# A graph layer on one core: transposing the count matrices by DMA, scaling the node values, and summing three rows at a time

## The chip, the core and the metric

The kernel runs on one core of a Trainium2 chip. The metric is the device time of one execution in microseconds (us). TensorE (PE in the profile) multiplies matrices, with a separate weight load (PEld) ahead of each matmul; VectorE (DVE), ScalarE (ACT) and GpSimd (POOL) are the elementwise engines; SyncE (SP) issues most of the DMA transfers.

## The reference

There are 6250 nodes with 256 features each, and 200,000 edges (src, dst), sorted by dst. A gated graph layer is followed by a mixture of eight small networks:

```python
edge_index = jnp.stack([src, dst])
x = x + gnn(layernorm(x), edge_index, W1, b1, W2, b2)
x = x + ffn(layernorm(x)[None], Wr, br, W1, b1, g1, be1, m1, v1, W2, b2, ..., Wo, bo)[0]

def gnn(x, edge_index, W1, b1, W2, b2):
    row, col = edge_index[0], edge_index[1]
    neigh = x[col]
    w = sigmoid(relu(neigh @ W1 + b1) @ W2 + b2)
    num = segment_sum(neigh * w, row); den = segment_sum(w, row)
    return where(den > 0, num / maximum(den, 1e-12), 0.0)
```

So each node's row, weighted by a gate that depends on that node alone, is added to the rows of the nodes that it has edges to. The second part (three dense layers for each of eight experts, weighted by a softmax) is not touched by the change.

## The kernel before

The 6250 nodes are 49 tiles of 128 rows, and two tiles make a pair; there are 25 pairs (NPAIR), the last of one tile only.

**First stage.** It normalises the rows, computes the gate of each node, and writes each node's gated values to a scratch tensor in memory as float16 in a high and a low part (2 x 258 columns, VW = 258). The gate is split into a power of two, `gate_p2`, and a rest; the values hold the rest only. For each tile, lists of the edges that leave its nodes are made.

**Second stage, the rounds.** There is one round for each pair b. The engines work on different pairs in the same round:

- VectorE makes one-hot tiles for pair b+2 (`hot`, L1326): 16 operations for `hot_lo` and 16 for `hot_hi`.
- TensorE multiplies them into counts (`count`, L882): 32 units of 4 matmuls. ScalarE copies each unit from PSUM to `counts` in bf16 (`take_counts`, L672), and it widens the lists for a later pair (`widen`, L679). `counts[par]` is 128 partitions by 98 rows of 128 elements, 49 rows for each of the two tiles.
- TensorE transposes the counts of pair b+1 against an identity (`transpose_counts`, L891), 98 transposes of 128 by 128 in 14 groups of 7. ScalarE takes each group from PSUM to `counts_t` and multiplies it by the tile's `gate_p2` column as it goes (`take_transposed`, L688).
- TensorE multiplies the transposed counts of pair b with the pair's values in `vring` (`sums`, L907): 49 output rows, each of 2 tiles x 2 parts = 4 matmuls with 258 columns. The rows go into PSUM in slots: seven groups (s) of seven rows, each group in slots of 2, 2, 2 and 1 rows (`SLOTS_OF`), 28 slots in a round. Slots alternate between two pairs of PSUM banks (4, 5 and 6, 7). VectorE adds each slot to `acc` (`take_sum`, L1339), which frees the banks (`sum_ps_free`); TensorE waits for that two slots later.
- SyncE loads the values of pair b+2 after the sums of round b (L441).

The order on each engine is written out by hand: on TensorE each slot of sums is followed by one or two count units and, after every other slot, by one group of transposes; on VectorE each slot is followed by one or two `hot` operations. Rounds 0 to 21 are in a hardware loop of two rounds (`rounds`, 11 passes); rounds 22, 23 and 24 are written out. Counts of pairs 0 and 1 and the transposes of pair 0 stand ahead of round 0. Rounds 23 and 24 make no counts; round 24 mixes its sums with the next stage's first steps on VectorE (`LAST_ORDER`). In rounds 23 and 24 SyncE also loads the rows of x again (`x_again`) and the expert weights (`w_stage`), which ScalarE and GpSimd split into two parts.

**Third stage.** The eight experts, in chunks of rows.

A separate slow path (`pool.If`, `dve.If`) is there for inputs that break the fast path's assumptions, chosen by `general`.

Of the kernel before, what the change touches and what calls it, by code (L numbers as in the profile page):

```python
# [4 lines left out]
P = 128  # L5
# [46 lines left out]
HS = 7  # L52
NS = NHI // HS
SLOTS_OF = ((0, 2), (2, 2), (4, 2), (6, 1))
NSL = len(SLOTS_OF)
SPR = NS * NSL
# [22 lines left out]
def program(nc, x, dst, edges, g_w1, g_b1, g_w2, g_b2, f_wr, f_br, f_w1, f_b1, f_g1, f_be1, f_m1, f_v1,  # L79
# [6 lines left out]
    with stack:  # L86
# [25 lines left out]
        flags = sb(stack, "flags", [P, 2], f32)  # L112
# [4 lines left out]
        p2_round = [sb(stack, f"p2_round{i}", [P, 2], f32) for i in range(2)]  # L117
# [170 lines left out]
        p2_ready = sem("p2_ready")  # L288
        cnt_ps = sem("cnt_ps")
        cnt_ps_free = sem("cnt_ps_free")  # L290
        tp_ps = sem("tp_ps")
        tp_ps_free = sem("tp_ps_free")
# [44 lines left out]


# [59 lines left out]
        def _(sp):  # L398
# [170 lines left out]
        def _(act):  # L569
# [97 lines left out]
            act.sem_inc(tp_ps_free, 2)  # L667
# [15 lines left out]
            def take_transposed(b, par, s, tile):  # L683

                if s == 0 and tile == 0:
                    act.wait_ge(p2_ready, b + 1)
                act.wait_ge(tp_ps, b * 2 * NS + 2 * s + tile + 1)
                act.activation(counts_t[par][tile][:, s * HS * P:(s + 1) * HS * P], psum[:, 2 + tile, :].bitcast(bf16)[:, 0:HS * P],  # L688
                               ACT.Copy, scale=p2_round[par][:, tile:tile + 1]).then_inc(tp_ps_free, 1)
# [6 lines left out]
            for slot in range(SPR):  # L696
                for u in units_of(slot):
                    take_counts(1, 1, u)
                if slot % 2 == 0:
                    take_transposed(0, 0, slot // NSL, slot % NSL // 2)  # L700

            def body(b, par, has_next, has_next2, tiles):
                for s in range(NS):
                    for k in range(NSL):
                        if has_next2:
                            for u in units_of(s * NSL + k):
                                take_counts(b + 2, par, u)
                        if s == 0 and k == 0 and (not isinstance(b, int) or b + 3 < NPAIR):
                            widen(b + 3, 1 - par)
                        if has_next and k % 2 == 0:  # L710
                            take_transposed(b + 1, 1 - par, s, k // 2)
# [13 lines left out]
            act.wait_ge(sum_ps, (NPAIR - 1) * SPR)  # L725
            round_weights(0)
# [67 lines left out]
        def _(pe):  # L794
# [67 lines left out]
            pe.matmul(psum[:, 7, 8:10], ones_sq[:, :], flags[:, :], start=True, stop=True).then_inc(general_total, 1)  # L862
# [23 lines left out]
            def transpose_counts(b, par, s, tile):  # L886
                if s == 0 and tile == 0:
                    pe.wait_ge(cnt_ps_free, (b + 1) * NU + 2)
                pe.wait_ge(tp_ps_free, b * 2 * NS + 2 * s + tile + 1)
                for r in range(HS):  # L890
                    last = pe.transpose(psum[:, 2 + tile, :].bitcast(bf16)[:, r * P:(r + 1) * P],  # L891
                                        counts[par][:, tile * NHI + s * HS + r, :], ident16[:, :])
                last.then_inc(tp_ps, 1)

            def sums(b, par, s, k, tiles):
                if k == 0:
                    pe.wait_ge(tp_ps_free, b * 2 * NS + 2 * s + 4)
                if s == 0 and k == 0:
                    pe.wait_ge(v_in[par], (b - par) * 8 + 16)
                slot = s * NSL + k  # L900
                pe.wait_ge(sum_ps_free, b * SPR + slot + 1)
                first, n = SLOTS_OF[k]
                for r in range(n):
                    hi = s * HS + first + r
                    for tile in range(tiles):
                        for half in range(2):
                            last = pe.matmul(psum[:, 4 + 2 * (slot % 2) + r, 0:VW], counts_t[par][tile][:, hi * P:(hi + 1) * P],  # L907
# [6 lines left out]
            for slot in range(SPR):  # L914
                for u in units_of(slot):
                    count(1, u)
                if slot % 2 == 0:
                    transpose_counts(0, 0, slot // NSL, slot % NSL // 2)

            def body(b, par, has_next, has_next2, tiles):  # L920
                for s in range(NS):
                    for k in range(NSL):
                        sums(b, par, s, k, tiles)
                        if has_next2:
                            for u in units_of(s * NSL + k):
                                count(b + 2, u)
                        if has_next and k % 2 == 0:
                            transpose_counts(b + 1, 1 - par, s, k // 2)
# [4 lines left out]
            pe.wait_ge(tp_ps_free, NPAIR * 2 * NS + 2)  # L933
# [112 lines left out]
        def _(dve):  # L1046
# [286 lines left out]
            def take_sum(b, s, k):  # L1333
                slot = s * NSL + k
                first, n = SLOTS_OF[k]
                rows = acc[:, s * HS + first:s * HS + first + n, :]
# [7 lines left out]
            take_p2(0, 0)  # L1344
# [8 lines left out]
            def residual(s):  # L1353
                t0 = s * HS
                dve.wait_ge(sum_ps_free, (NPAIR - 1) * SPR + (s + 1) * NSL + 2)
# [85 lines left out]
            def body(b, par, has_next, has_next2, tiles):  # L1441
                if not has_next:
                    for what, s in LAST_ORDER:
                        if what == "sum":
                            for k in range(NSL):
                                take_sum(b, s, k)
# [17 lines left out]
                for s in range(NS):  # L1464
                    for k in range(NSL):
                        take_sum(b, s, k)
                        if s == 0 and k == 0:
                            take_p2(b + 1, 1 - par)
                        slot = s * NSL + k
                        for op in range(HOT_OPS * NCG * slot // SPR, HOT_OPS * NCG * (slot + 1) // SPR):  # L1470
                            later, at = divmod(op + HOT_OPS * LEAD, HOT_OPS * NCG)
                            if not isinstance(b, int) or b + 2 + later < NPAIR:
                                hot(b + 2 + later, (par + later) % 2, at)
# [108 lines left out]
```

## Time and profile before

| | us |
|---|---|
| median of 3 runs | 2028.68 (2028.09 to 2031.71) |
| profiled execution, its time | 2026.84 |
| profiled execution, its span | 2025.2 |
| TensorE busy | 1815.4 (90%) |
| VectorE busy | 1507.8 (74%) |
| ScalarE busy | 1396.4 (69%) |
| GpSimd busy | 146.1 (7%) |

The span runs from the first to the last instruction; the time of the execution has 1.64 us more around it. Busy time is a mean over stages. First stage: from 0 to about 181 us. Lead-in of counts: to 227 us. Rounds 0 to 22: to about 1045 us; rounds 23 and 24: to about 1148 us; the experts: to the end. The mean granted clock of TensorE is 0.948 of full speed.

### The profile page before, as it was taken

Reading aid. Unit: us, or ns where it says so; the run is one execution under the profiler, and the core shown is the slowest. Engines: PE = TensorE matmul, PEld = TensorE weight load, DVE = VectorE, ACT = ScalarE, POOL = GpSimd, SP = SyncE. Lnnn points to the kernel's source line nnn. Section 1 sums busy time; section 2 is a strip of 40 time slices with the busy share of each in tenths; the row PEclk is TensorE's granted clock in tenths of the full one; section 3 lists DMA queues with packets and bytes.
Section 4 is the critical chain, followed back from the end, with each engine's and each line's share of the span. In section 5 each row is a group of like instructions: output and inputs, shape, how many; then the busy total and the mean of one; then the engine's idle time right before and its main releaser. Section 6 shows DMA issues by size and latency. Waiting matters only on the chain. (4 is left out here: it accounts for less than half of the span.)

```text
span 2025.2 us, 43537 instructions
## 1 busy us (share of the span) xinstructions
PE 1815.4 (90%) x16004; PEld 1608.0 (79%) x16004; DVE 1507.8 (74%) x3137; ACT 1396.4 (69%) x2320; POOL 146.1 (7%) x129
## 2 busy tenths in 40 slices
PE   0665899999999999999994599999999999999998
PEld 0543789889888988988983499988888888888887
DVE  5958889889889988988978767655555555555554
ACT  5646978778777877877872377766666666666664
POOL 4773000000000000000003100000000000000000
PEclk9775999999999999999996699999999999999999
DMA  6552000000000000000032200000000000000000
GB/s 209 160 179 65 2 13 7 8 12 7 13 7 13 7 7 13 7 13 7 10 105 78 76 9 1 9 9 11 11 1 12 11 1 11 11 12 1 11 11 11
DMA packets 46468, 58.82 MB, mean 29 GB/s; under 512 B 4215, under 2 KB 42159, under 8 KB 46284
## 3 DMA queue, kind: packets, MB, share of 16 engines
q1 hardware_dynamic: 40684, 39.59, 6.3%
q0 software_dynamic: 5600, 16.44, 2.6%
q8 instruction: 157, 2.57, 0.5%
q14 instruction: 27, 0.22, 0.0%
HBM read 43.10 MB, written 12.92 MB: 28 GB/s over the span
## 5 line engine op out<-in xcount | busy, mean ns | idle before, releaser
L907 PE MATMUL psum<-vring,counts_t 128*128 128x258 f16 x4802 | 664.3, 278 | 64.0 <-issue 34.4
L907 PEld LDWEIGHTS psum<-vring,counts_t 128*128 128x128 bf16 x4802 | 442.6, 99 | 129.8 <-issue 43.3
L1494 DVE TENSOR_TENSOR h_lo<-relu_out,h_hi 128x512 fp32r<-128x512 f32 (+1 forms) x416 | 274.1, 660 | 353.4 <-ACT h_hi L761 351.8
L759 ACT ACTIVATE relu_out<-psum,bn_cols 128x512 f32<-128x512 f32 (+1 forms) x416 | 315.0, 757 | 291.2 <-PE psum L991 283.5
L672 ACT ACTIVATE counts<-psum 128x392 bf16<-128x392 f32 x800 | 384.2, 497 | 176.4 <-PE psum L882 165.6
L1339 DVE TENSOR_TENSOR acc<-acc,psum 128x516 f32<-128x516 f32 (+1 forms) x700 | 431.7, 618 | 84.8 <-PE psum L907 81.2
L688 ACT ACTIVATE counts_t<-psum,p_round 128x896 bf16<-128x896 bf16 x350 | 352.5, 1007 | 14.9 <-PE psum L891 13.7
L761 ACT ACTIVATE h_hi<-psum,bn_cols 128x512 fp32r<-128x512 f32 (+1 forms) x416 | 312.4, 751 | 0.0
L882 PE MATMUL psum<-hot_hi,hot_lo 128*128 128x98 bf16 x3200 | 262.0, 210 | 16.0 <-ACT counts L672 11.2
L1326 DVE TENSOR_TENSOR hot_lo<-wide_lo,iota_lo 128x1024 bf16<-128x1024 bf16 x400 | 271.6, 683 | 2.9 <-PE psum L882 2.9
L882 PEld LDWEIGHTS psum<-hot_hi,hot_lo 128*128 128x128 bf16 x3200 | 216.2, 99 | 44.9 <-ACT counts L672 12.0
L1326 DVE TENSOR_TENSOR hot_hi<-wide_hi,iota_hi 128x800 bf16<-128x800 bf16 x400 | 217.6, 566 | 0.0
L891 PE MATMUL psum<-ident,counts 128*128 128x128 bf16 x2450 | 199.0, 222 | 1.3 <-ACT counts L672 0.2
L1505 DVE SCALAR_TENSOR_TENSOR acc<-psum,expert_w,acc 128x256 f32 (+1 forms) x392 | 163.5, 476 | 6.0 <-PE psum L1005 6.0
L1005 PE MATMUL psum<-w_hi,h_hi 128*128 128x256 f32 x784 | 157.4, 282 | 4.9 <-DVE h_lo L1494 4.9
L1005 PE MATMUL psum<-w_lo,h_hi 128*128 128x256 f32 x784 | 157.5, 283 | 0.0
L1005 PE MATMUL psum<-w_hi,h_lo 128*128 128x256 f32 x784 | 156.9, 282 | 0.0
L891 PEld LDWEIGHTS psum<-ident,counts 128*128 128x128 bf16 x2450 | 152.4, 99 | 3.8 <-issue 2.9
L1005 PEld LDWEIGHTS psum<-w_hi,h_hi 128*128 128x128 f32 x784 | 126.7, 189 | 14.5 <-DVE h_lo L1494 8.0
L991 PE MATMUL psum<-xt_hi,w_hi 128*128 128x512 f32 (+1 forms) x416 | 128.2, 390 | 0.6 <-issue 0.6
L991 PE MATMUL psum<-xt_hi,w_lo 128*128 128x512 f32 (+1 forms) x416 | 124.9, 382 | 0.0
L991 PE MATMUL psum<-xt_lo,w_hi 128*128 128x512 f32 (+1 forms) x416 | 124.6, 381 | 0.0
(163 smaller groups left out, 1941.8 us busy)
## 6 DMA issues: line engine op xcount, KB each, us to landing
values_scratch<-vs SPq DMA_DIRECT2D x7, 906.5 KB, 5.1
x_sb<-in_x_dram SPq DMA_DIRECT2D x7, 896.0 KB, 9.5
x_again<-in_x_dram SPq DMA_DIRECT2D x7, 896.0 KB, 5.2
vring<-values_scratch SPq DMA_DIRECT2D x24, 258.0 KB, 2.9
out_dram<-acc SPq DMA_DIRECT2D x10, 512.0 KB, 2.9
w_stage<-in_L_ffn_W_dram SPq DMA_DIRECT2D x4, 1024.0 KB, 11.2
w_stage<-in_L_ffn_Wo_dram SPq DMA_DIRECT2D x2, 1024.0 KB, 7.7
out_dram<-acc SPq DMA_DIRECT2D x3, 384.0 KB, 2.9
```

Of the source, the lines that this page charges most:

```text
L672: act.activation(counts[par][:, :, u * UC:(u + 1) * UC], src, ACT.Copy).then_inc(cnt_ps_free, 1)
L688: act.activation(counts_t[par][tile][:, s * HS * P:(s + 1) * HS * P], psum[:, 2 + tile, :].bitcast(bf16)[:, 0:HS * P], ACT.Copy, scale=p2_ ...
L759: act.activation(relu_out[layer][m][:, 0:n * P], psum[:, 2 * layer + m, 0:n * P], ACT.Relu, bias=shift, scale=scale)
L761: act.activation(h[0][:, m, 0:n * P], psum[:, 2 * layer + m, 0:n * P], ACT.Relu, bias=shift, scale=scale).then_inc(layer_read[layer], 1)
L882: last = pe.matmul(psum[:, u % 2, c * 2 * NHI:(c + 1) * 2 * NHI], hot_lo[g % RING][:, col, :], hot_hi[g % RING][:, col, 0:2 * NHI], start= ...
L891: last = pe.transpose(psum[:, 2 + tile, :].bitcast(bf16)[:, r * P:(r + 1) * P], counts[par][:, tile * NHI + s * HS + r, :], ident16[:, :])
L907: last = pe.matmul(psum[:, 4 + 2 * (slot % 2) + r, 0:VW], counts_t[par][tile][:, hi * P:(hi + 1) * P], vring[par][:, tile, half * VW:(half ...
L991: last = pe.matmul(psum[:, 2 * l + m, 0:n * P], w_split[l][w][:, e, k, m * P:(m + 1) * P], src[a][:, k, 0:n * P], start=(i == 0 and k == 0 ...
L1005: last = pe.matmul(psum[:, 4 + j // 2, (j % 2) * D:(j % 2 + 1) * D], h2[a][:, k, j * P:(j + 1) * P], w_split[2][w][:, e, k, :], start=(i = ...
L1326: last = dve.tensor_tensor(out_[g % RING][:, c0:c0 + n, :].rearrange("p c (m r) -> p c m r", r=SUB), src[par][:, g * CG + c0:g * CG + c0 + ...
L1339: dve.tensor_tensor(rows, rows, psum[:, bank:bank + n, 0:VW], ALU.add).then_inc(sum_ps_free, 1)
L1494: dve.tensor_tensor(h[1][:, m, 0:n * P], relu_out[l][m][:, 0:n * P], h[0][:, m, 0:n * P].bitcast(f32), ALU.subtract).then_inc(h_ready[l], 1)
```

## The change

The counts of a pair are transposed by two DMA transposes that SyncE issues, one for each tile, from `counts` to `counts_t` in SBUF, one round ahead. The transposes on TensorE and their copies on ScalarE go, and with them PSUM banks 2 and 3. The factor `gate_p2`, which those copies applied, is applied to the loaded values instead, by one operation on ScalarE for each tile (`scale_values`, in the middle of the round ahead). Slots of sums have three rows (`SUM_N`), 17 in a round (SPR; the last has one row), and alternate between banks 2 to 4 and 5 to 7. VectorE's small copy of `gate_p2` in each round goes. Seven small VectorE operations at the end of the first stage find out whether a `gate_p2` is under 2^-11 and, if one is, choose the slow path.

```diff
-SLOTS_OF = ((0, 2), (2, 2), (4, 2), (6, 1))
-NSL = len(SLOTS_OF)
-SPR = NS * NSL
+SUM_N = 3
+SPR = -(-NHI // SUM_N)
+MIN_P2 = 2.0 ** -11
...
+        def sum_rows(slot):
+            return slot * SUM_N, min(SUM_N, NHI - slot * SUM_N)
...
+            def turn_counts(b, par, tiles):
+                for tile in range(tiles):
+                    sp.dma_start_transpose(counts_t[par][tile][:, :].rearrange("c (j l) -> c j l", l=P),
+                                           counts[par][:, tile * NHI:(tile + 1) * NHI, :].rearrange("l j c -> l (j c)")).then_inc(turned[par], 16)
+
+            sp.wait_ge(cnt_ps_free, NU + 2)
+            turn_counts(0, 0, 2)
             def body(b, par, has_next, has_next2, tiles):
+                if has_next:
+                    sp.wait_ge(cnt_ps_free, (b + 2) * NU + 2)
+                    sp.sem_inc(turn_counted, 1)
+                    sp.wait_ge(sum_ps_free, b * SPR + 2)
+                    sp.sem_inc(turn_room, 1)
+                    turn_counts(b + 1, 1 - par, 2 if not isinstance(b, int) or b + 2 < NPAIR else NT - 2 * (NPAIR - 1))
                 if has_next2:
                     sp.wait_ge(sum_ps, SPR * (b + 1))
                     load_values(b + 2, par, ...)
...
             def take_counts(b, par, u):
+                if u == 0 and not (isinstance(b, int) and b < 2):
+                    act.wait_ge(turned[par], (b - par) * 16)
...
-            def take_transposed(b, par, s, tile):
...
+            def scale_values(b, par, tiles):
+                act.wait_ge(v_in[par], (b - par) * 8 + 16)
+                for tile in range(tiles):
+                    last = act.activation(vring[par][:, tile, :], vring[par][:, tile, :], ACT.Copy, scale=p2_fold[:, bass.ds(2 * b + tile, 1)])
+                last.then_inc(v_scaled, 1)
...
-            def transpose_counts(b, par, s, tile):
...
+            def sums(b, par, slot, tiles):
+                if slot == 0:
+                    pe.wait_ge(turned[par], (b - par) * 16 + 16 * tiles)
+                    pe.wait_ge(v_scaled, b + 1)
                 pe.wait_ge(sum_ps_free, b * SPR + slot + 1)
-                first, n = SLOTS_OF[k]
+                first, n = sum_rows(slot)
...
             for u in range(NU):
                 count(0, u)
-            for slot in range(SPR):
-                for u in units_of(slot):
-                    count(1, u)
-                if slot % 2 == 0:
-                    transpose_counts(0, 0, slot // NSL, slot % NSL // 2)
+            for u in range(NU):
+                count(1, u)
...
+            after(dve.tensor_reduce(out=too_small[:, :], in_=gate_p2[:, 0:NT], axis=AX.X, op=ALU.min))
+            settle()
+            after(dve.tensor_scalar(flags[:, 2:3], too_small[:, :], MIN_P2, None, ALU.is_lt))
+            settle()
             dve.tensor_reduce(out=flags[:, 1:2], in_=slot_ok[:, :, SLOT], axis=AX.X, op=ALU.max).then_inc(general_count, 1)
             dve.wait_ge(general_total, 1)
+            after(dve.tensor_scalar(too_small[:, :], psum[:, 7, 10:11], 1.0, None, ALU.min))
+            settle()
+            after(dve.tensor_tensor(unsorted[:, :], unsorted[:, :], too_small[:, :], ALU.max))
+            after(dve.tensor_scalar(too_small[:, :], too_small[:, :], -1.0, 1.0, ALU.mult, ALU.add))
+            settle()
+            after(dve.tensor_scalar(p2_fold[:, :], gate_p2[:, :], too_small[:, :], None, ALU.mult))
...
-                bank = 4 + 2 * (slot % 2)
+                bank = 2 + SUM_N * ((slot + par) % 2)
                 dve.tensor_tensor(rows, rows, psum[:, bank:bank + n, 0:VW], ALU.add).then_inc(sum_ps_free, 1)
-            def take_p2(b, par):
-                dve.tensor_copy(p2_round[par][:, :], gate_p2[:, bass.ds(2 * b, 2)]).then_inc(p2_ready, 1)
```

## Rows read from the trace of the kernel before

**Rows 1.** Busy time by stretch (length; each engine's busy time, instructions; granted clock; DMA share; GB/s).

```profile
228.00:1012.30 784.30, 748.79 (x9293) 676.46 (x9291) 725.10 (x1343) 619.23 (x1058) 0.00 (x0) 0.98 0.03 9
1045.30:1076.20 30.90, 29.71 (x301) 24.41 (x302) 19.71 (x33) 16.51 (x17) 0.45 (x1) 1.00 0.51 165
1076.20:1148.40 72.20, 25.72 (x114) 16.62 (x114) 64.93 (x131) 12.65 (x11) 26.72 (x6) 0.57 0.34 107
1148.40:2025.20 876.80, 864.64 (x5210) 780.17 (x5210) 505.92 (x1099) 580.10 (x887) 0.00 (x0) 0.99 0.03 8
```

**Rows 2.** Groups by line, 228 to 1012.3 us (busy us, mean ns | idle before, releaser).

```profile
L907 PE MATMUL psum<-vring,counts_t 128*128 128x258 f16 x4312 | 593.0, 277 | 34.4 <-issue 34.4
L672 ACT ACTIVATE counts<-psum 128x392 bf16<-128x392 f32 x706 | 340.9, 496 | 165.1 <-PE psum L882 154.9
L688 ACT ACTIVATE counts_t<-psum,p_round 128x896 bf16<-128x896 bf16 x308 | 309.8, 1006 | 0.0
L679 ACT ACTIVATE wide_lo<-lo_list 128x512 bf16 x22 | 13.7, 621 | 0.0
```

**Rows 3.** Timeline of PE, rounds 5 and 6 (start, length, what).

```profile
436.74 0.51 PE L882 MATMUL psum<-hot_hi,hot_lo 128*128 128x98 bf16 x8
440.49 1.75 PE L907 MATMUL psum<-vring,counts_t 128*128 128x258 f16 x8 [3.23 <-issue]
...
446.75 1.05 PE L907 MATMUL psum<-vring,counts_t 128*128 128x258 f16 x8
447.64 0.34 PE L882 MATMUL psum<-hot_hi,hot_lo 128*128 128x98 bf16 x4
447.82 0.55 PE L891 MATMUL psum<-ident,counts 128*128 128x128 bf16 x7
448.21 1.06 PE L907 MATMUL psum<-vring,counts_t 128*128 128x258 f16 x8
```

**Rows 4.** Timeline of DVE in round 6.

```profile
442.27 0.69 DVE L1339 TENSOR_TENSOR acc<-acc,psum 128x516 f32<-128x516 f32 x1 [3.62 <-PE psum L907]
...
450.51 0.69 DVE L1339 TENSOR_TENSOR acc<-acc,psum 128x516 f32<-128x516 f32 x1
451.12 1.05 DVE L1326 TENSOR_TENSOR hot_hi<-wide_hi,iota_hi 128x800 bf16<-128x800 bf16 x2
452.08 0.41 DVE L1339 TENSOR_TENSOR acc<-acc,psum 128x258 f32<-128x258 f32 x1
452.42 0.68 DVE L1326 TENSOR_TENSOR hot_lo<-wide_lo,iota_lo 128x1024 bf16<-128x1024 bf16 x1
453.02 0.68 DVE L1339 TENSOR_TENSOR acc<-acc,psum 128x516 f32<-128x516 f32 x1
```

**Rows 5.** Busy time by stretch, two us after a loop jump.

```profile
442.00:444.00 2.00, 2.00 (x18) 1.71 (x16) 1.36 (x3) 1.40 (x3) 0.00 (x0) 0.50 0.00 0
```

**Rows 6.** Timeline of PE in the lead-in, last counts of pair 0 and first sums.

```profile
201.19 0.48 PE L882 MATMUL psum<-hot_hi,hot_lo 128*128 128x98 bf16 x4 [0.29 <-ACT counts L672]
...
226.91 1.06 PE L907 MATMUL psum<-vring,counts_t 128*128 128x258 f16 x8
```

**Rows 7.** DMA of the page: queue (packets, MB, share of 16 engines), issues (KB, us to landing).

```profile
q1 hardware_dynamic: 40684, 39.59, 6.3%
...
x_again<-in_x_dram SPq DMA_DIRECT2D x7, 896.0 KB, 5.2
vring<-values_scratch SPq DMA_DIRECT2D x24, 258.0 KB, 2.9
```

**Rows 8.** DMA of 0 to 14 us, small loads: queue.

```profile
DMA packets 1795, 0.26 MB, mean 19 GB/s; under 512 B 1372, under 2 KB 1790, under 8 KB 1795
q1 hardware_dynamic: 1795, 0.26, 13.5%
```

**Rows 9.** DMA of one loop pass, 440.4 to 512.1 us: the instruction queue.

```profile
q8 instruction: 9, 0.15, 0.8%
```

**Rows 10.** Timeline of DVE at the end of the first stage.

```profile
177.16 0.24 DVE L1259 TENSOR_REDUCE flags<-slot_ok 128x1 f32<-128x50 bf16 x1 [0.15 <-DVE hi L1214]
```

More of the change, by code:

```diff
@@ L116, in program @@
         gate_p2 = sb(stack, "gate_p2", [P, NT2], f32)
-        p2_round = [sb(stack, f"p2_round{i}", [P, 2], f32) for i in range(2)]
+        p2_fold = sb(stack, "p2_fold", [P, NT2], f32)
         lists = ExitStack()
@@ L695, in _ @@
             widen(2, 0)
[L696 to L711 removed]
+            scale_values(0, 0, 2)
+            for u in range(NU):
+                take_counts(1, 1, u)
+            def body(b, par, has_next, has_next2, tiles):
+                for slot in range(SPR):
+                    if has_next2:
+                        for u in units_of(slot):
+                            take_counts(b + 2, par, u)
+                    if slot == 0 and (not isinstance(b, int) or b + 3 < NPAIR):
+                        widen(b + 3, 1 - par)
+                    if slot == SPR // 2 and has_next:
+                        scale_values(b + 1, 1 - par, 2 if not isinstance(b, int) or b + 2 < NPAIR else NT - 2 * (NPAIR - 1))
             rounds(act, body)
@@ L725, in _ @@
             act.wait_ge(sum_ps, (NPAIR - 1) * SPR)
+            act.wait_ge(turned[(NPAIR - 1) % 2], 16 * (NPAIR - 1) + 16 * (NT - 2 * (NPAIR - 1)))
             round_weights(0)
@@ L884, in count @@
                 last.then_inc(cnt_ps, 1)
-            def transpose_counts(b, par, s, tile):
[L887 to L900, printed above, removed]
+            def sums(b, par, slot, tiles):
+                if slot == 0:
+                    pe.wait_ge(turned[par], (b - par) * 16 + 16 * tiles)
+                    pe.wait_ge(v_scaled, b + 1)
                 pe.wait_ge(sum_ps_free, b * SPR + slot + 1)
-                first, n = SLOTS_OF[k]
+                first, n = sum_rows(slot)
                 for r in range(n):
-                    hi = s * HS + first + r
+                    hi = first + r
                     for tile in range(tiles):
                         for half in range(2):
-                            last = pe.matmul(psum[:, 4 + 2 * (slot % 2) + r, 0:VW], counts_t[par][tile][:, hi * P:(hi + 1) * P],
+                            last = pe.matmul(psum[:, 2 + SUM_N * ((slot + par) % 2) + r, 0:VW], counts_t[par][tile][:, hi * P:(hi + 1) * P],
                                              vring[par][:, tile, half * VW:(half + 1) * VW],
@@ L913, in _ @@
                 count(0, u)
-            for slot in range(SPR):
-                for u in units_of(slot):
-                    count(1, u)
-                if slot % 2 == 0:
-                    transpose_counts(0, 0, slot // NSL, slot % NSL // 2)
-            def body(b, par, has_next, has_next2, tiles):
[L921 to L928, printed above, removed]
+            for u in range(NU):
+                count(1, u)
+            def body(b, par, has_next, has_next2, tiles):
+                for slot in range(SPR):
+                    sums(b, par, slot, tiles)
+                    if has_next2:
+                        for u in units_of(slot):
+                            count(b + 2, u)
             rounds(pe, body)
@@ L1444, in body @@
                         if what == "sum":
-                            for k in range(NSL):
-                                take_sum(b, s, k)
+                            for slot in sum_slots(s):
+                                take_sum(b, par, slot)
                         elif what == "rows":
@@ L1463, in body @@
                     return
[L1464 to L1473, printed above, removed]
+                for slot in range(SPR):
+                    take_sum(b, par, slot)
+                    for op in range(HOT_OPS * NCG * slot // SPR, HOT_OPS * NCG * (slot + 1) // SPR):
+                        later, at = divmod(op + HOT_OPS * LEAD, HOT_OPS * NCG)
+                        if not isinstance(b, int) or b + 2 + later < NPAIR:
+                            hot(b + 2 + later, (par + later) % 2, at)
             rounds(dve, body)
```

31 lines of the change are left out of this document (13 added, 18 removed).

## Prediction

> **What bounds the kernel now.** First the busy times by stretch: the third stage has TensorE busy for 865 of 877 us [rows 1], and the change doesn't touch it. The rounds are where to look: 784.3 us for rounds 0 to 21, that is 35.65 us a round or 71.3 us a loop pass, with TensorE busy for 749 and VectorE for 725 [rows 1]. (4312 sum matmuls are 22 rounds of 196, so the stretch holds 22 rounds [rows 2].) Two engines that are both over 90% busy can't be told apart by shares; the timelines do it, read from start to start, since busy times overlap the next instruction.
>
> TensorE: eight sum matmuls take 447.64 - 446.75 = 0.89 us, a count unit 0.18, seven transposes 0.39 [rows 3]. A round has 196 sums (21.8), 32 units (5.8) and 14 groups of transposes (5.5): 33.0 us. VectorE: a 2-row sum takes 0.61 (450.51 to 451.12), a 1-row sum 0.34, a `hot_hi` 0.48, a `hot_lo` 0.60 [rows 4]. A round has 21 x 0.61 + 7 x 0.34 + 16 x 0.48 + 16 x 0.60 = 32.5 us. So TensorE is the bound by half a microsecond only, and VectorE stands right behind it. ScalarE waited 155 us for counts [rows 2] and is far from it.
>
> Two rounds of TensorE are 66.0 us; a pass takes 71.3. The other 5.3 are the loop jump: TensorE issues nothing for 3.2 us (34.4 us over the stretch) [rows 2, 3], then runs for some microseconds at a granted clock of 0.50, which is the lower level, 1.2 GHz [rows 5]; the first eight sums there take 1.75 us where eight take 1.05 later [rows 3]. VectorE stood still for 3.62 us there [rows 4].
>
> **The change part by part.**
>
> *Transposes off TensorE.* 5.5 us of each round go, leaving 27.6. But VectorE had 32.5, so the gain isn't 5.5: VectorE becomes the bound.
>
> *Three-row slots.* From one row (0.34) to two (0.61) adds 0.27, so I put three rows at 0.88: 16 x 0.88 + 0.34 = 14.4 instead of 15.2 us; with the hot operations 31.7 us a round. The bound falls by 33.0 - 31.7 = 1.3 us a round from this alone. Slots two apart share banks, so two slots (3.8 us of VectorE) must hold one slot of sums (12 x 0.11 = 1.33), its units (0.36) and the eviction (0.88): 2.6 us, so the hand-over fits.
>
> *The loop jump.* VectorE now runs behind TensorE. When sum slot 14 is evicted, TensorE has the 1-row slot 16 and two units left (0.8), then the 3.2 without issue, then twelve slow sums (1.33 and, as eight cost 0.70 more there [rows 3], 1.05 on top: 2.4): 6.5 with 0.1 for the hand-over. VectorE has slots 15 and 16 and some six hot operations left, 4.4 us. It waits 2.1, and about 1 more in the second slot, still at the low clock. I take 3.2 a pass: 2 x 31.7 + 3.2 = 66.6 instead of 71.3, so 4.7 x 11 = 52 us. Bounds: nothing lost at the jump (63.4; 87 us gained), or VectorE loses its old 3.62, another 1 and about 1.5 for its own restart, which the old wait hides (69.5; 20 us gained).
>
> *The DMA transposes.* No trace here has one; this decides the case. A pair is 2 x 128 x 6272 x 2 bytes = 3.21 MB. The transposes of pair b+1 are issued when the sums of round b-1 are evicted and must have landed when round b+1 begins, so they have one round, less about 2 us from issue to landing (258 KB took 2.9, of which 0.9 is the bytes: 16 engines at the price below) [rows 7]. Prices: the hardware queue moved 39.59 MB in 6.3% of 16 engines' span (2041 engine-us) [rows 7], so by bytes a pair costs 10.4 us. By the loads of x, 896 KB in 5.2 us [rows 7], 18.6. By pieces: a source row of 128 elements is 256 bytes, 12,544 pieces, 784 to an engine. In the first 14 us 1795 packets, 1372 of them under 512 bytes, took 13.5% of 16 engines: 16.8 ns each [rows 8], so 13.2 us. The queue's mean packet over the whole run took 50.2 ns (2041 us over 40,684) [rows 7], so 39.4. If each 32-byte piece of 16 elements that is written cost a small packet: 6272 to an engine, 105 us. I take 13 to 19 us, since the small-packet row is nearest in size to the source rows and agrees with the copies; then it is covered by a round of sums, and a round stays at VectorE's 31.7. That cover holds up to about 33 us; beyond it every microsecond is paid 23 times.
>
> The Trainium skill has figures on both sides, none measured here. "DMA: Bandwidth & Descriptors", section "Latency and other measured facts", gives 261 GB/s for a DMA transpose; by it a pair takes an estimated 12.3 us. "VectorE: DVE Perf Modes", section "The three transpose paths" and the rules after it, speaks against the change: 1309 ns for 128 x 128 by DMA against 390 on TensorE, and TensorE where a PSUM destination will do. The transposes here start 56 ns apart on TensorE [rows 3], so the second figure is no pace; if the first were one, 98 of them would be an estimated 128 us a pair.
>
> *Scaling the values.* Two ScalarE operations of 516 elements a round, near the 0.62 of the 512-element widening [rows 2], against 14 x 1.0 removed. ScalarE's load falls from some 28 to 16 us a round; no cost. They wait for values loaded half a round earlier; count copies are queued behind that wait, and behind those TensorE's counts.
>
> *Lead-in.* The last counts of pair 0 are done at 202 us, and the first sums start at 226.9 [rows 6]. Now the counts of pair 1 take VectorE's 16 x (0.48 + 0.60) = 17.3, to 220 with the hand-over; the transposes, 202 + 16 + 2 = 220, or 224 at 19. I take 222: 4.9 gained.
>
> *Rounds 22 and 23.* Round 22 has no jump: 1.3. Round 23 has no hot operations, so TensorE's 5.5 goes in full, if one tile's transpose (half a pair's price) lands within it. The loads of x and weights now queue behind that transpose, 7 to 10 us later. In round 24 VectorE is busy for 65 of 72 us [rows 1] and its order is the same; I take nothing, with 4 us either way for GpSimd's weight splits falling elsewhere.
>
> *End of the first stage.* Seven small VectorE operations on the path to the first counts, at most 0.24 each [rows 10]: 1.5 us lost.
>
> Sum: -52 - 1.3 - 5.5 - 4.9 + 1.5 = -62 from the profiled execution's 2026.84, 1965. The median of the runs is 1.84 above that execution: **1966 us**. This case's own range, from the bounds of the jump (-87, -20) and 12 us for lead-in and last rounds: 1930 to 2003.
>
> **The rivals.**
>
> *The transposes don't fit (slower).* If each 256-byte piece costs the 50.2 ns of the mean packet, a pair takes 39.4 + 2 = 41.4 us, and rounds follow the DMA queue: each pair's transposes wait for the one before. +5.75 x 23 rounds = +132, the first sums 202 + 41.4 = 243 (+16.5), round 23 still -5.5, +1.5: 2171, as a median 2173. The point from which it decides is 33.6 us, 95 GB/s or 43 ns a piece. For it: the 50 ns are measured on most of this kernel's packets. Against: those held 973 bytes on average, and small ones took 16.8.
>
> *The transposes go in 32-byte pieces (much slower).* 105.4 + 2 = 107 us a pair: +71.7 x 23, +82 ahead of the first sums, +24 in round 23: about 3785. For it: each source row ends as one element on each of 128 partitions, so the written runs are short. Against: the row that prices it counts whole packets, not writes.
>
> (The 1309 ns of the Trainium skill, "VectorE: DVE Perf Modes", taken as a pace, would lead to the same side, with 128 us a pair.)
>
> *The gain is eaten (little change).* The transposes fit, but start just at the loop jump, where TensorE's instructions come through the DMA engines too: 9 packets of 16 KB a pass [rows 9]. If each jump takes 3 us longer, and VectorE the upper bound at the jump, a pass is 72.5 and only lead-in and round 23 remain: 2005 to 2035. Against: in round 23 the DMA engines are 51% busy at 165 GB/s and TensorE still has 29.7 of 30.9 us [rows 1].
>
> *The change doesn't run.* A `gate_p2` under 2^-11 sends everything to the slow path. It would need a gate near 1/2048; with these inputs the smallest of all gates is 0.06, worked out from the reference. No chance given.
>
> **How the numbers follow.** Fits and gains, 1930 to 2003: 0.62. Eaten: 0.05, of which a part each is faster, same and slower. Mean-packet price or near it (transposes of 33 to 45 us): 0.16. Short pieces or a serial pace: 0.17. The predicted time is that of the first. The range leaves out the last case and the first one's low end: 1935 to 2180. Within 0.2% (4 us, about what a measurement of this kernel can tell from no change): 0.03; faster 0.64; slower 0.33.
>
> **What would show it.** Right: no L891 and no L688 in the new trace; DMA transposes that land 13 to 21 us after issue; a 3-row sum near 0.88 us from start to start; loop passes of 65 to 69 us with VectorE over 93% busy; ScalarE under 60% in the rounds. Wrong: TensorE's first sum of each round released by a DMA (the transposes don't fit); idle time of TensorE at the jump well above 3.4 us (fetch behind the transposes); VectorE waiting for sums in every slot, not only after the jump.

## The result, and the profile after

| | before | after |
|---|---|---|
| median of the runs, us | 2028.38 (2026.72 to 2031.71, 4 runs) | 1924.3 (1921.55 to 1925.63, 4 runs) |
| ratio | | 0.9483 (95% interval 0.9467 to 0.95) |
| profiled execution, its time / its span, us | 2026.84 / 2025.2 | 1921.55 / 1919.9 |

The change makes the kernel faster by 104 us. The forecast was 1966, so the side was right, and the size too small: the time lies below the range of 1935 to 2180.

Busy time by stretch of the changed kernel (columns as in [rows 1]): rounds 0 to 21, round 23, round 24, the experts, and one loop pass.

```profile
223.30:918.70 695.40, 652.60 (x7130) 553.22 (x7128) 693.24 (x1072) 363.61 (x792) 0.00 (x0) 1.00 0.48 110
949.80:973.00 23.20, 22.54 (x204) 19.29 (x204) 15.96 (x19) 2.48 (x5) 0.00 (x0) 1.00 0.99 290
973.00:1044.50 71.50, 26.44 (x128) 18.52 (x128) 65.92 (x124) 14.51 (x12) 27.11 (x6) 0.61 0.34 109
1044.50:1919.90 875.40, 862.47 (x5210) 777.77 (x5210) 505.70 (x1099) 579.97 (x887) 0.00 (x0) 1.00 0.03 9
380.40:443.73 63.33, 59.34 (x652) 50.28 (x649) 63.33 (x99) 33.08 (x72) 0.00 (x0) 1.00 0.48 110
```

In the first and last of these rows the third busy time, VectorE's, fills the stretch: 693.24 of 695.40 and 63.33 of 63.33 us. Hardly anything else costs a round time. A pass takes 63.33 us (71.3 before), a round 31.66. The granted clock is 1.00 over all the rounds, where it was 0.98 [rows 1].

Groups by line and shape of the changed kernel, 300 to 900 us:

```profile
L915 PE MATMUL psum<-vring,counts_t 128*128 128x258 f16 x3717 | 470.7, 274 | 37.8 <-DVE acc L1349 29.3
L1349 DVE TENSOR_TENSOR acc<-acc,psum 128x774 f32<-128x774 f32 x304 | 286.4, 942 | 0.0
L695 ACT ACTIVATE counts<-psum 128x392 bf16<-128x392 f32 x606 | 270.4, 495 | 286.3 <-PE psum L901 286.2
L709 ACT ACTIVATE vring<-vring,p_fold 128x516 f16<-128x516 f16 x38 | 25.2, 715 | 0.0
```

TensorE's sums used to wait for "issue" [rows 2]. Now they wait for VectorE (`DVE acc L1349`), and the 304 three-row sums of VectorE wait for nothing (0.0). The bound has gone from one engine to the other. Timeline of DVE inside a round (start, length, what):

```profile
416.95 0.94 DVE L1349 TENSOR_TENSOR acc<-acc,psum 128x774 f32<-128x774 f32 x1
417.82 0.67 DVE L1337 TENSOR_TENSOR hot_lo<-wide_lo,iota_lo 128x1024 bf16<-128x1024 bf16 x1
418.43 0.55 DVE L1337 TENSOR_TENSOR hot_hi<-wide_hi,iota_hi 128x800 bf16<-128x800 bf16 x1
418.91 0.94 DVE L1349 TENSOR_TENSOR acc<-acc,psum 128x774 f32<-128x774 f32 x1
```

From start to start a three-row sum takes 417.82 - 416.95 = 0.87 us. The timeline of PE at a loop jump, which answers to the jump in [rows 3]:

```profile
411.26 0.62 PE L915 MATMUL psum<-vring,counts_t 128*128 128x258 f16 x4 [0.21 <-DVE acc L1349]
411.72 0.52 PE L901 MATMUL psum<-hot_hi,hot_lo 128*128 128x98 bf16 x8
413.10 1.51 PE L915 MATMUL psum<-vring,counts_t 128*128 128x258 f16 x12 [0.86 <-DVE acc L1349]
```

The 3.23 us in which TensorE issued nothing are gone; what is left is 0.86 us of waiting for VectorE, and the sums that follow run at full pace (12 in 1.51). The queue of SyncE over a pass:

```profile
380.40 0.38 SPq L449 DMA_DIRECT2D vring<-values_scratch  x1
383.01 12.18 SPq L455 DMA_TRANSPOSE counts_t<-counts  x2
412.06 0.38 SPq L449 DMA_DIRECT2D vring<-values_scratch  x1
414.67 12.25 SPq L455 DMA_TRANSPOSE counts_t<-counts  x2
443.73 0.38 SPq L449 DMA_DIRECT2D vring<-values_scratch  x1
```

And the DMA of that pass, packets, queue and issues:

```profile
DMA packets 25760, 6.95 MB, mean 110 GB/s; under 512 B 25248, under 2 KB 25760, under 8 KB 25760
## 3 DMA queue, kind: packets, MB, share of 16 engines
q1 hardware_dynamic: 25760, 6.95, 47.8%
...
counts_t<-counts SPq DMA_TRANSPOSE x4, 7.6
```

Two readings matter. The transposes of a pair are on the queue for 12.2 us, a tile for 6.1, and the second lands 7.6 us after its issue: some 13.7 us from first issue to last landing, well inside a round of 31.66. And the instruction queue, 9 packets a pass before [rows 9], has no row at all: TensorE's loop pass isn't fetched again.

Where the 105.3 us of span went, by the same marks in both traces:

| stretch | before | after | gained | forecast |
|---|---|---|---|---|
| up to the first sums | 226.9 [rows 6] | 223.3 | 3.6 | 3.4 (4.9 less 1.5) |
| rounds 0 to 21 | 783.9 | 695.4 | 88.5 | 52 |
| round 22 | 33.2 | 31.1 | 2.1 | 1.3 |
| round 23 | 29.8 | 23.1 | 6.7 | 5.5 |
| round 24 | 75.9 | 72.9 | 3.0 | 0 |
| experts | 875.5 | 874.1 | 1.4 | 0 |

Of the 43 us that the forecast missed, 36.5 are in the second line.

### The profile page after: what moved, and what is told of

Read it like the earlier page. It is cut to its first block and busy times, and to the rows that moved or that the text cites. A ratio compares the mean times of both kernels' runs of the same rounds, so it can differ in the third digit from the quotient of the medians.

```text
span 1919.9 us, 37038 instructions
## 1 busy us (share of the span) xinstructions
PE 1695.6 (88%) x13554; PEld 1465.3 (76%) x13554; DVE 1475.2 (77%) x2843; ACT 1106.2 (58%) x2019; POOL 146.6 (8%) x129
## 5 line engine op out<-in xcount | busy, mean ns | idle before, releaser
L915 PE MATMUL psum<-vring,counts_t 128*128 128x258 f16 x4802 | 611.5, 276 | 72.4 <-DVE acc L1349 62.3
L695 ACT ACTIVATE counts<-psum 128x392 bf16<-128x392 f32 x800 | 356.7, 495 | 357.0 <-PE psum L901 356.9
L1349 DVE TENSOR_TENSOR acc<-acc,psum 128x774 f32<-128x774 f32 (+1 forms) x425 | 387.1, 912 | 15.2 <-PE psum L915 15.0
L1337 DVE TENSOR_TENSOR hot_lo<-wide_lo,iota_lo 128x1024 bf16<-128x1024 bf16 x400 | 261.7, 674 | 1.5 <-ACT wide_hi L702 1.5
L901 PE MATMUL psum<-hot_hi,hot_lo 128*128 128x98 bf16 x3200 | 220.9, 211 | 15.5 <-ACT counts L695 10.4
L901 PEld LDWEIGHTS psum<-hot_hi,hot_lo 128*128 128x128 bf16 x3200 | 190.3, 99 | 35.5 <-ACT counts L695 9.9
L992 PE MATMUL psum<-h_hi,w_hi 128*128 128x512 f32 (+1 forms) x416 | 124.0, 379 | 0.0
L992 PE MATMUL psum<-h_hi,w_lo 128*128 128x512 f32 (+1 forms) x416 | 123.5, 378 | 0.0
L992 PE MATMUL psum<-h_lo,w_hi 128*128 128x512 f32 (+1 forms) x416 | 123.4, 378 | 0.0
```

Source lines behind the costliest of these rows:

```text
L901: last = pe.matmul(psum[:, u % 2, c * 2 * NHI:(c + 1) * 2 * NHI], hot_lo[g % RING][:, col, :], hot_hi[g % RING][:, col, 0:2 * NHI], start= ...
L915: last = pe.matmul(psum[:, 2 + SUM_N * ((slot + par) % 2) + r, 0:VW], counts_t[par][tile][:, hi * P:(hi + 1) * P], vring[par][:, tile, hal ...
L992: last = pe.matmul(psum[:, 2 * l + m, 0:n * P], w_split[l][w][:, e, k, m * P:(m + 1) * P], src[a][:, k, 0:n * P], start=(i == 0 and k == 0 ...
L1337: last = dve.tensor_tensor(out_[g % RING][:, c0:c0 + n, :].rearrange("p c (m r) -> p c m r", r=SUB), src[par][:, g * CG + c0:g * CG + c0 + ...
```

## The experiments

Theory: the gain has two parts of about equal size. TensorE's loop pass is now short enough that it isn't fetched again at the jump, and the bound of a round has moved from TensorE to VectorE. Rivals: the jump still costs, but VectorE's backlog hides it; the time follows TensorE's work and not the fetch; the transposes cost something in the rounds after all. Each time below is a median of four runs; ratios are to the kernel before on the same chip (2027.46, 2027.78, 2029.74 and 2028.19 us in the four groups of runs).

**No jump in either kernel.** The loop is written out: all 25 rounds as straight code, the same operations in the same order.

```diff
-            with eng.Fori(0, (NPAIR - 3) // 2) as i:
-                for par in range(2):
-                    body(2 * i + par, par, True, True, 2)
-            for b in range((NPAIR - 3) // 2 * 2, NPAIR):
+            for b in range(NPAIR):
```

Applied to the kernel before:

> The kernel before with all 25 rounds written out, no hardware loop. If the 5.3 us that each loop pass loses over TensorE's 66.0 us of work belongs to the jump (its instructions are fetched again there), 11 jumps go: 2028 - 58 = 1970 us, 1963 to 1980, and TensorE shows no idle time put down to issue between rounds. Rival: the stop belongs to something else at the start of every second round, or straight code has to be fetched all the time and starves TensorE: 2028 us or more.

Applied to the kernel after:

> The changed kernel with all 25 rounds written out. If its jump costs nothing any more (TensorE's pass is short enough not to be fetched again), this is the changed kernel's time, 1924 us within 4. Rival: a part of the jump is still paid somewhere: 1915 us or less.

Measured: before without its loop 1978.16 us (0.9757, 0.9741 to 0.9773); after without its loop 1923.71 (0.9487, 0.9471 to 0.9503), the changed kernel's own time. So the jump cost the kernel before 49.3 us, and it costs the kernel after nothing. In the unrolled kernel of before, the queue of SP shows five loads of values, one a round:

```profile
327.60 133.90 SPq L438 DMA_DIRECT2D vring<-values_scratch  x5
```

With about 0.4 us for the last one, four rounds take 133.5 us, 33.37 each, and TensorE waits for nothing between 300 and 900 us. That is TensorE's round of before; the forecast had 33.0. With the loop, the waits of PE from 228 to 1012 us (who waited for what, us, times, longest) are:

```profile
PE psum L907 <- issue: 34.4, 10, 3.7
```

Eleven passes have ten jumps, with one stop at each, 3.44 us in the mean. From load to load of the values, a round of this kernel takes 33.4 us without a jump and 38.2 to 38.4 with one, so a jump costs 4.9 us, 49 for ten. Straight code is fetched as well, 61 packets of the instruction queue between 300 and 900 us, without a stop: fetching alone isn't the cost, the return to the top of the loop is.

**A longer pass in the changed kernel.** Four rounds to a pass instead of two, so four jumps and not ten, with twice the matmuls in a pass (1296 instead of 648; a pass of before had 844).

```diff
-            with eng.Fori(0, (NPAIR - 3) // 2) as i:
-                for par in range(2):
-                    body(2 * i + par, par, True, True, 2)
-            for b in range((NPAIR - 3) // 2 * 2, NPAIR):
+            with eng.Fori(0, (NPAIR - 3) // 4) as i:
+                for k in range(4):
+                    body(4 * i + k, k % 2, True, True, 2)
+            for b in range((NPAIR - 3) // 4 * 4, NPAIR):
```

> The changed kernel with four rounds in a loop pass instead of two (5 passes, rounds 20 to 24 written out), so that a pass has 1296 matmuls on TensorE, against 648 in the changed kernel and 844 before. Theory: the length of the pass decides. Then instructions are fetched again at each jump, TensorE stands about 3.3 us without issue there, VectorE's backlog hides a part, and 2 to 3.2 us are lost at each of 5 jumps: 1934 to 1940 us. Rival: what removed the loss is that TensorE now waits for VectorE and its sequencer gets ahead, whatever the length: 1924 us within 4.

Measured: 1950.03 us (0.9619, 0.9602 to 0.9635). Fewer jumps, and slower by 26: the stop is back, and the instruction queue has 58 packets between 300 and 900 us. Timeline of PE at a jump of this kernel:

```profile
480.70 0.52 PE L901 MATMUL psum<-hot_hi,hot_lo 128*128 128x98 bf16 x8
485.09 2.23 PE L915 MATMUL psum<-vring,counts_t 128*128 128x258 f16 x10 [3.87 <-issue]
488.69 0.59 PE L915 MATMUL psum<-vring,counts_t 128*128 128x258 f16 x2 [1.38 <-issue]
```

and its busy time by stretch there:

```profile
486.00:488.00 2.00, 1.32 (x7) 0.75 (x5) 0.00 (x0) 0.00 (x0) 0.00 (x0) 0.50 1.53 56
```

TensorE issues nothing for 3.87 us, does ten sums, stops for another 1.38, and runs at a granted clock of 0.50 (1.2 GHz). VectorE does nothing in these 2 us. From load to load of the values, rounds without a jump take 31.65 us; the four with one take 37.4 to 38.3, so a jump costs about 6.3. The theory's side is shown, but the size that I expected of it was too small. Timeline of DVE there:

```profile
483.47 1.06 DVE L1337 TENSOR_TENSOR hot_hi<-wide_hi,iota_hi 128x800 bf16<-128x800 bf16 x2
489.32 0.96 DVE L1349 TENSOR_TENSOR acc<-acc,psum 128x774 f32<-128x774 f32 x1 [4.79 <-PE psum L915]
492.23 0.96 DVE L1349 TENSOR_TENSOR acc<-acc,psum 128x774 f32<-128x774 f32 x1 [1.34 <-PE psum L915]
```

VectorE does have a backlog: it works until 484.53, 3.3 us into TensorE's stop, which begins at 481.22. But the first slot of the next pass is ready only at 489.32, and VectorE waits 4.79 us for it and 1.34 for the next. These 6.1 us are nearly all that the jump costs. The second stop falls where the next pair's transposes run (issued at 483.66). That alone doesn't make it: with 840 matmuls a pass (below) they run there too, and no second stop comes. Its cause stays open.

**Only the length of the pass.** Two rounds to a pass again, and one, two or three redundant matmuls added to each unit of counts. They repeat the unit's last matmul into the same place, so the result is the same and only TensorE has more to do: 712, 776 and 840 matmuls in a pass.

```diff
-                for c in range(UC):
+                for c in list(range(UC)) + [UC - 1] * 1:
```

(and `* 2`, `* 3`.) One more:

> The changed kernel with the last matmul of each count unit done twice (same result): 712 matmuls in a loop pass of TensorE in place of 648, 1.4 us more work a round (27.6 to 29.1 of 31.66). Work alone would cost nothing: 1924 us within 4. If a pass of this length is already fetched again at the jump: 10 jumps at about 6.3 us, 1980 to 1990.

Two more:

> The same with two more: 776 matmuls in a pass, TensorE 30.5 of 31.66 us. Work alone: 1924 to 1932 us (little room is left for hand-overs). If a pass of this length is fetched again: 1980 to 1995.

Three more:

> The same with three more: 840 matmuls in a pass, as good as the 844 of the kernel before, and TensorE's work 31.9 us a round, level with VectorE. If length decides, TensorE's instructions are fetched again by DMA at each jump as in the kernel before: 1924 + 10 x 5 to 6.3 and 7 to 23 for the work, 1980 to 2010, with instruction packets in the loop. If the transposes as such (their form, or ScalarE's copies behind them) made the loss: 1930 to 1947 and none.

Measured: 1924.76 us (0.9485, 0.9469 to 0.9501), 2001.43 (0.9866, 0.985 to 0.9882) and 1990.72 (0.9809, 0.9793 to 0.9825). The first 64 matmuls of a pass are free, and the next 64 cost 77 us. Waits of PE with two more, 300 to 900 us (who waited for what, us, times, longest):

```profile
PE psum L915 <- issue: 49.0, 16, 4.4
PE psum L915 <- DVE acc L1349: 2.1, 9, 0.3
```

The instruction queue in the same stretch, from the DMA of this kernel:

```profile
q8 instruction: 75, 1.23, 0.9%
```

The queue of SP there, loads of values alone (the transposes between them are left out):

```profile
323.24 0.38 SPq L449 DMA_DIRECT2D vring<-values_scratch  x1
...
354.59 0.38 SPq L449 DMA_DIRECT2D vring<-values_scratch  x1
...
392.45 0.38 SPq L449 DMA_DIRECT2D vring<-values_scratch  x1
...
423.89 0.38 SPq L449 DMA_DIRECT2D vring<-values_scratch  x1
```

The 16 waits are two at each of eight jumps. Rounds without a jump take 31.4 us (323.24 to 354.59, 392.45 to 423.89), the one with a jump 37.9. That one is the shortest of the ten: over the whole loop they take 37.9 to 42.7, 39.9 in the mean, so a jump costs 8.5 us. With one more there is no packet of the instruction queue in the same stretch, and TensorE waits only for VectorE. These runs differ in TensorE's matmuls alone, so the packets are TensorE's. So it is not TensorE's work that costs, but the pass being fetched again, and the point where that begins lies between 712 and 776 matmuls a pass, with the weight load of each and the waits that this kernel has among them. Why 776 is slower than 840 is partly seen: 776 has two stops at every jump (3.4 to 4.4 us, and 1.1 to 4.4), and 840 has one of 3.4 to 4.6, with 6.4 us for a jump. Why the second stop is missing there stays open.

**Two-row slots in the changed kernel.** Undoes that part alone: 25 slots a round, 24 of two rows and one of one.

```diff
-SUM_N = 3
+SUM_N = 2
```

> The changed kernel with slots of two rows (25 slots) in place of three. If VectorE bounds a round (31.66 us), the round goes to 24 x 0.61 + 0.34 + 17.3 = 32.3 us, 0.65 more for 23 rounds: 1939 us, 1935 to 1945. If the transposes or TensorE bound it: 1924 us within 4.

Measured: 1937.89 us (0.9555, 0.9539 to 0.9571), 13.6 slower than with three rows. Busy time from 300 to 900 us:

```profile
300.00:900.00 600.00, 546.69 (x6040) 467.14 (x6038) 600.00 (x1064) 321.43 (x671) 0.00 (x0) 1.00 0.46 105
```

VectorE is busy for all 600 us, and its round is 32.18 us from load to load. So the three-row slots bring some 14 of the 104 us, and the other parts work without them.

**The transposes twice and three times.** SyncE repeats the transposes of a pair into the same place and waits in between; the result is the same, the DMA work doubles or triples. The waits of the readers are raised to match (not shown).

```diff
-                for tile in range(tiles):
-                    sp.dma_start_transpose(counts_t[par][tile][:, :]...).then_inc(turned[par], 16)
+                for again in range(2):
+                    if again > 0:
+                        sp.wait_ge(turned[par], (b - par) * 32 + again * 16 * tiles)
+                        sp.sem_inc(turn_room, 1)
+                    for tile in range(tiles):
+                        sp.dma_start_transpose(counts_t[par][tile][:, :]...).then_inc(turned[par], 16)
```

Twice:

> The changed kernel with each pair's two transposes issued twice, the second time after the first has landed (same result). Two transposes take 12.25 us on the queue and 1.6 more to land, so a pair needs about 27.7 us, less than the round of 31.66. If the transposes are hidden behind a round, only the lead-in pays (pair 0: about 11 us, since the first sums would wait to 204 + 27.7 = 232 instead of 223): 1933 us, 1928 to 1938. If their traffic slows the engines or the round has less room than thought: 1945 us or more.

Three times:

> The same three times: 3 x 13.85 = 41.5 us for a pair, more than a round. If the rounds then follow the DMA queue, a round is 41.5 to 42.5 us: 23 x 10.3 = 237, and 22 in the lead-in, 0 to 19 in round 23: 2183 to 2210 us, slower than the kernel before. Rival: the queue takes them faster when they follow each other, or the wait falls elsewhere: under 2100 us.

Measured: twice 1941.9 us (0.9575, 0.956 to 0.9591), three times 2184.98 (1.0779, 1.0761 to 1.0797). With the transposes twice, busy time from 300 to 900 us:

```profile
300.00:900.00 600.00, 561.91 (x6126) 476.10 (x6127) 597.38 (x925) 311.89 (x679) 0.00 (x0) 1.00 0.93 212
```

and the queue of SP over a round:

```profile
332.75 0.39 SPq L449 DMA_DIRECT2D vring<-values_scratch  x1
335.34 26.28 SPq L459 DMA_TRANSPOSE counts_t<-counts  x4
364.40 0.38 SPq L449 DMA_DIRECT2D vring<-values_scratch  x1
```

With the DMA engines 93% busy at 212 GB/s the round is 31.65 us, as before the doubling: in the steady rounds the transposes cost nothing, and doubled ones cost nothing either. The run is 17.6 us slower all the same, 21.2 in the spans of the profiled executions. Of these 10.8 are ahead of the first sums (223.28 to 234.10, for the first transposes have no cover), 4.9 are in the first rounds after them, and 5.5 come after round 22. Of these, 2.6 come before the last sums, where the expert weights stand behind the transposes on SyncE's queue and ScalarE now waits for them (in the changed kernel this wait, 19.6 us, ended with TensorE's sums); 2.9 are in the experts, which is no more than executions differ there (below). I had the first of these parts but not the others, hence the miss. Timeline of ACT there:

```profile
993.29 1.91 ACT L739 ACTIVATE w_hi<-w_stage 128x2048 fp32r<-128x2048 f32 x1 [25.05 <-DMA w_stage<-in_L_ffn_W_dram]
```

Three times is beyond the cover. Waits of PE, 300 to 900 us:

```profile
PE psum L919 <- DMA counts_t<-counts: 135.4, 14, 13.5
```

and the queue of SP over a round:

```profile
501.09 0.38 SPq L449 DMA_DIRECT2D vring<-values_scratch  x1
502.18 40.52 SPq L459 DMA_TRANSPOSE counts_t<-counts  x6
543.01 0.39 SPq L449 DMA_DIRECT2D vring<-values_scratch  x1
```

Rounds follow the transposes, 41.9 us here, and the kernel is slower than before. This is the rival "The transposes don't fit", made real: at 39.4 + 2 us a pair it was worked out at 2173, and the run with 40.5 on the queue takes 2185.

**Fewer, longer hot operations.** If VectorE is the bound after, and TensorE was before, then 16 `hot` operations of twice the size in place of 32 should help the kernel after and leave the kernel before where it was.

```diff
-HOT_OPS = 4
+HOT_OPS = 2
...
-                g, kind, half = op // HOT_OPS, op % HOT_OPS // 2, op % 2
+                g, kind = op // HOT_OPS, op % 2
...
-                n, c0 = CG // 2, half * (CG // 2)
+                n, c0 = CG, 0
```

In the kernel after:

> The changed kernel with VectorE's one-hot operations joined in twos (16 a round of 2048 and 1600 elements, in place of 32). From 0.60 us for 1024 elements and 0.48 for 800, an operation costs 0.05 us whatever its size, so 16 fewer save 0.85 us of VectorE a round. If VectorE bounds the round: 23 x 0.85 = 19, and 1 to 2 in the lead-in: 1904 us, 1900 to 1910. If something else has become the bound, or longer operations keep sums waiting: 1918 us or more.

In the kernel before:

> The same joining in the kernel before. If TensorE with its transposes bounded the round there, VectorE's 0.85 us a round is worth nothing: 2028 us within 6. If VectorE bounded it: 2010 us or less.

Measured: after 1898.79 us (0.9362, 0.9346 to 0.9377), 25.5 better than the change and the fastest of all, and somewhat more than expected (a round falls by 1.09 us, not 0.85); before 2054.82 (1.0129, 1.0112 to 1.0146), 27 us slower. The first, busy time from 300 to 900 us:

```profile
300.00:900.00 600.00, 570.25 (x6354) 491.31 (x6352) 600.00 (x649) 323.74 (x706) 0.00 (x0) 1.00 0.48 111
```

VectorE still fills the stretch, with a round of 30.57 us: it is the bound, and what shortens its work shortens the kernel. In the kernel before, the same stretch:

```profile
300.00:900.00 600.00, 563.93 (x6788) 500.61 (x6787) 515.00 (x724) 453.23 (x773) 0.00 (x0) 0.96 0.04 9
```

and the wait of DVE in it:

```profile
DVE acc L1339 <- PE psum L907: 85.6, 109, 4.1
```

Here neither engine fills it. The 109 waits of VectorE for sums in 600 us are six or seven a round, and rounds without a jump take 34.5 us in place of 33.4. I expected no change. Two causes were left for it: the slots of two rows, whose banks come free late when an eviction stands behind a long operation; or TensorE, which as the bound can't catch up what such an eviction costs it. A last run tells them apart, the changed kernel with both edits (`SUM_N = 2` and the long operations):

> The changed kernel with both edits: slots of two rows, and 16 hot operations of twice the size. If the kernel before lost 27 us with long hot operations because its slots have two rows (an eviction behind a long operation holds TensorE and then VectorE), the loss shows here too: 1935 us or more, with VectorE waiting for sums. If it lost them because TensorE was its bound and has no slack to catch up after a late eviction, then TensorE, without the transposes, catches up here: 1912 us (1937.9 with two rows, less the 25.5 that the long operations gave with three), a range of 1907 to 1918, and VectorE busy for the whole stretch.

Measured: 1918.44 us (0.946, 0.9444 to 0.9475), 19.5 better than two-row slots alone. Busy time from 300 to 900 us:

```profile
300.00:900.00 600.00, 562.31 (x6210) 480.14 (x6211) 597.58 (x787) 330.06 (x691) 0.00 (x0) 1.00 0.48 111
```

VectorE has no wait for sums in this stretch. So two-row slots with long operations aren't enough to cost time; it fits that TensorE, free of the transposes, catches up, and had no room for that before, but that is argued and not shown. That the gain is 19.5 and not 25.5 stays open.

## Why the prediction was right in direction and short in size

**What bounds the kernel.** Right that TensorE was the bound with VectorE just behind. Its round is 33.37 us as run without the jump, not the 33.0 added up from start-to-start times, so the jumps cost 4.55 us on the mean of the eleven passes and not the 5.3 that was left over. There are ten jumps and not eleven, at 4.9 us each.

**The bound after.** Right: VectorE, 31.66 us a round against 31.7 forecast, with 0.87 for a three-row sum against 0.88. The drop is 33.37 - 31.66 = 1.71 us a round instead of 1.3. Of rounds 0 to 21 that is 38.7 us (783.9 - 22 x 33.37 = 49.8 is the jump's, 88.5 - 49.8 the bound's), where the forecast had 22 x 1.3 = 28.6.

**The step that failed: "The loop jump".** It took 3.2 us a pass still lost after the change; the trace has 0. The 49.8 us of the jump are gained whole, where the step had 2.1 x 11 = 23. Its lower bound, "nothing lost at the jump (63.4; 87 us gained)", is what happened: 63.33 us a pass and 88.5 gained. The step was wrong in two ways. It took for granted that the pass would be fetched again, as in [rows 9], while the change takes 196 of 844 matmuls out of it: with 648 or 712 it isn't, with 776 it is. And its price for a pass that is fetched was too small: where the fetch was brought back by a longer pass, a jump cost 6.3 us (four rounds), 8.5 (776 matmuls) and 6.4 (840), above the 4.9 of before. A pass with 776 took 71.3 us in the mean, more than the step's upper bound of 69.5. With four rounds VectorE's backlog was what the step had, 4.4 us from the end of slot 14's eviction (480.09 to 484.53). What it had too small is TensorE's side, 6.5 us until the next slot is ready, where the trace has 9.2 (480.09 to 489.32), with a second stop that the kernel before doesn't have.

**The DMA transposes.** Right that they fit, and a little below the low end: 12.2 us on the queue and 13.7 to the last landing, against 13 to 19 and 2 more. A pass has 25,760 packets in 47.8% of 16 x 63.33 engine-us, 18.8 ns each, nearly all of them under 512 bytes; the small-packet row that the step chose gave 16.8. Two pairs have 2 x 12,544 source rows, nearly the number of packets, so the source row of 256 bytes is the piece. (By the loads of x a pair should have been 18.2 us and not 18.6, for a KB of the profile is 1024 bytes; nothing hangs on it.) By queue time a pair's 3.21 MB move at 3.21 / 12.18 = 264 GB/s, and at 234 up to the last landing. The first agrees with the 261 GB/s that the Trainium skill, "DMA: Bandwidth & Descriptors", section "Latency and other measured facts", gives for a transpose whose middle dimension isn't contiguous. The Trainium skill's 1309 ns for 128 x 128 by DMA ("VectorE: DVE Perf Modes", section "The three transpose paths") is no pace here: 98 such blocks take 12.18 us, 124 ns each. The rule of the Trainium skill on the same page, section "Rules for kernel authors", to use TensorE where PSUM will do would have been the wrong choice for this kernel, where TensorE was the bound and the DMA engines were 3% busy [rows 1].

**The rivals.** "The transposes don't fit" is wrong at this size, and true once they are tripled. "32-byte pieces" is wrong. "The gain is eaten" is wrong for the changed kernel, for nothing is fetched at the jump; its mechanism, a dearer jump with VectorE as the bound, is real where the pass is longer (8.5 us with 776 matmuls, 3.6 more than before).

**The small terms.** Scaling the values costs 0.715 us an operation, not 0.62, and nothing on the path: ScalarE is busy for 364 of 695 us, 52%. Lead-in and end of the first stage together 3.6 against 3.4, by luck: the first one-hot operation is 2.5 us later (180.77 to 183.30) where 1.5 was put, and the lead-in gains 6.1 where 4.9 was put. Round 23: 6.7 against 5.5. The 3.0 us in round 24 were not foreseen. They are in the other runs too: from its first sum to its last, round 24 takes 47.8 to 48.7 us in the three runs of the kernel before (as it is, without its loop, with long operations) and 44.4 to 46.5 in the changed one with its transposes done once, and no run looked for the cause. The 1.4 in the experts show nothing: from the last sum to the end, the runs of both kernels take 899.5 to 904.9 us.

**The sum.** The profiled executions differ by 105.3 us, the forecast had 62. Of the 43 missing, 27 are the jump (49.8 - 23), 10 the bound (38.7 - 28.6), and the rest the rounds behind the loop and the experts.

## What to carry to other kernels

Before costing a change in a hardware loop, look at the instruction queue's packets for a pass: if the pass is fetched again at each jump, removing instructions may end that, and adding some may start it, each a step of tens of microseconds that no sum of durations shows. When work is taken off the bounding engine, the gain is the distance to the engine behind it, and work on that one pays next (here longer one-hot operations, 25.5 us more). Price a DMA transpose by its source rows as small packets, and give it a whole round of cover; then only the uncovered ends, before the first round and ahead of queued loads, pay for it.

## What was unexpected in the hardware

- A loop pass of TensorE with 712 matmuls (and their weight loads) was not fetched again, one with 776 was. Crossing it cost 77 us, with ten jumps.
- A jump with a fetch cost 4.9 us in the kernel before, whose DMA engines were 3% busy, and in the changed one, with transposes behind it, 6.3 (four rounds to a pass), 8.5 (776 matmuls) and 6.4 (840). TensorE's granted clock was 0.50 after it (442 to 444 us before, 486 to 488 with four rounds). Whether the transposes make the difference wasn't tried.
- DMA transposes within SBUF that keep the DMA engines 93% busy did not make the rounds longer, 31.65 us against 31.66. From 330 to 900 us a sum matmul lasted 274 ns with them and without the doubling, a three-row eviction 950 ns against 942.
- Longer VectorE operations made the changed kernel 25.5 us faster, and 19.5 with slots of two rows, but the kernel before 27 us slower.
